# Eight-core MLA attention block with a quantised gated FFN: int8 weights, scales broadcast on chip, resident activations and dequantisation issued one group ahead in the last stage

### Which function is being tuned?

```python
xn = _layernorm(x)                                  # x: (4, 2048, 4096) f32
s  = attention(xn)                                  # 32 heads, latent KV, causal, then @ w_out
# quantised linear: O = 4096 outputs, G = 32 groups of GS = 128 inputs
w = qweight.astype(float32) * scales + scaled_zeros # (4096, 32, 128), qweight in 0..15
g = silu(einsum('bsi,oi->bso', xn, w.reshape(4096, 4096)) + bias)
x = x + s * g
```

### What was edited?

The weights are held in HBM as int8 instead of int32, and the scales as one row of 4,096 f32 for each block instead of a copy for each partition. In the last stage the row is loaded into one partition and broadcast by eight fp32 matmuls with a column of ones; VectorE copies each result to bf16 and makes the multiply that GpSimd made. The int8 tile has two buffers. The normalised activations (8 MB) are loaded once and stay in SBUF, for which attention constants are freed earlier. The work goes in 16 groups of two blocks with both row halves at once, and the dequantisation of group g+1 is issued ahead of the matmuls of group g. The residual add takes 512 columns in one instruction instead of four times 128, and x and the output are laid out for one load and one store a block.

```diff
@@ -116,11 +116,10 @@
     d["wout_t"] = _tile2(inp["L0_attn_w_out"], 128, 128)
     q = inp["L0_ffn_qweight"].reshape(4096, 4096)
     qT = q.T
-    d["q_tiled"] = _tile2(qT, 128, 128).astype(np.int32)
+    d["q_tiled"] = _tile2(qT, 128, 128).astype(np.int8)
     sc = inp["L0_ffn_scales"].reshape(32, 128, 32)
-    sc = sc.transpose(0, 2, 1)[:, None]
-    d["scales_bc"] = np.ascontiguousarray(
-        np.broadcast_to(sc, (32, 128, 32, 128)))
+    d["sc_rows"] = np.ascontiguousarray(
+        sc.transpose(0, 2, 1).reshape(32, 4096))
     d["zT"] = np.ascontiguousarray(
         inp["L0_ffn_scaled_zeros"].reshape(4096, 32).T)
     d["bias_r"] = np.ascontiguousarray(
@@ -154,8 +153,8 @@
     own = _own_rows(h)
     xo = np.ascontiguousarray(x[b][own])
...
-        sa_keys = [("sa_scr", ob, th) for ob in range(32) for th in range(2)]
         with ExitStack() as ph:
             pe = ph.enter_context
-            qcb_i = [pe(nc.sbuf_tensor(f"qcb_i{i}", [128, 32 * 128], I32)) for i in range(1)]
-            qcb_bf = [pe(nc.sbuf_tensor(f"qcb_bf{i}", [128, 4096], BF16)) for i in range(1)]
+            xn_res = pe(nc.sbuf_tensor("xn_res", [128, 32 * NT], BF16))
+            w_grp = [pe(nc.sbuf_tensor(f"w_grp{i}", [128, 2 * 4096], BF16)) for i in range(2)]
+            qcb_i8 = [pe(nc.sbuf_tensor(f"qcb_i8{i}", [128, 4096], mybir.dt.int8)) for i in range(2)]
+            qcb_bf = pe(nc.sbuf_tensor("qcb_bf", [128, 4096], BF16))
             s_ob = [pe(nc.sbuf_tensor(f"s_ob{i}", [128, 4096], BF16)) for i in range(2)]
-            w_grp = [pe(nc.sbuf_tensor(f"w_grp{i}", [128, 4 * 4096], BF16)) for i in range(2)]
-            xnj = [pe(nc.sbuf_tensor(f"xnj{i}", [128, 1024], BF16)) for i in range(4)]
-            s_sl = [pe(nc.sbuf_tensor(f"s_sl{i}", [128, 2048], BF16)) for i in range(2)]
-            x_oh = [pe(nc.sbuf_tensor(f"x_oh{i}", [128, 2048], F32)) for i in range(2)]
-            g8 = pe(nc.sbuf_tensor("g8", [128, 8 * 512], BF16))
+            sc_row = pe(nc.sbuf_tensor("sc_row", [1, 4096], F32))
+            s_sl = [pe(nc.sbuf_tensor(f"s_sl{i}", [128, NT], BF16)) for i in range(2)]
+            x_bk = [pe(nc.sbuf_tensor(f"x_bk{i}", [128, NT], F32)) for i in range(2)]
+            g8 = [pe(nc.sbuf_tensor(f"g8_{i}", [128, NT], BF16)) for i in range(2)]
             m_tile = [pe(nc.sbuf_tensor(f"m_tile{i}", [128, 512], BF16)) for i in range(2)]
-            out_sb = [pe(nc.sbuf_tensor(f"out_sb{i}", [128, 2048], F32)) for i in range(2)]
+            out_sb = [pe(nc.sbuf_tensor(f"out_sb{i}", [128, NT], F32)) for i in range(2)]
             psD = [pe(nc.psum_tensor(f"psD{i}", [128, 512], F32)) for i in range(4)]
-            ps_trD = [pe(nc.psum_tensor(f"ps_trD{i}", [128, 512], BF16)) for i in range(2)]
+            ps_bc = [pe(nc.psum_tensor(f"ps_bc{i}", [128, 512], F32)) for i in range(2)]
+            ps_tr = [pe(nc.psum_tensor(f"ps_tr{i}", [128, 512], BF16)) for i in range(2)]
...
-            def dequant(og, bb):
-                gbk = og * 4 + bb
-                sl = bb % 2
-                b.step("Y", lambda e, gbk=gbk: e.dma_start(
-                    out=qcb_i[0][:].rearrange("p (j n) -> p j n", j=32),
-                    w=[("qcb_i",)], dma="qcb0")
-                b.step("G", lambda e, gbk=gbk, sl=sl: e.dma_start(
-                    out=s_ob[sl][:].rearrange("p (j n) -> p j n", j=32),
-                    in_=scales_bc_d[gbk]),
-                    w=[("s_ob", sl)], dma=f"sob{sl}")
-                b.step("S", lambda e: e.copy(qcb_bf[0][:], qcb_i[0][:]),
-                       r=[("qcb_i",)], w=[("qcb_bf",)])
-                b.step("G", lambda e, og=og, bb=bb, sl=sl: e.tensor_mul(
-                    w_grp[og % 2][:, bb * 4096:(bb + 1) * 4096], qcb_bf[0][:], s_ob[sl][:]),
-                    r=[("qcb_bf",), ("s_ob", sl)], w=[("w_grp", og % 2, bb)])
-
-            for og in range(8):
-                for bb in range(4):
-                    dequant(og, bb)
...
+            for jc in range(4):
+                b.step("Y", lambda e, jc=jc: e.dma_start(
+                    out=xn_res[:].rearrange("p (j n) -> p j n", j=32)[:, jc * 8:(jc + 1) * 8, :],
+                    in_=xn_scr[:].rearrange("(j p) n -> p j n", p=128)[:, jc * 8:(jc + 1) * 8, :]),
+                    r=["xn_scr"], w=[("xn_res", jc)], dma=f"xr{jc}")
+
+            def dequant(gbk):
+                buf = gbk % 2
+                wg = (gbk // 2) % 2
+                b.step("Y", lambda e, gbk=gbk, buf=buf: e.dma_start(
+                    out=qcb_i8[buf][:].rearrange("p (j n) -> p j n", j=32),
                     in_=q_tiled[gbk]),
+                    w=[("qcb_i8", buf)], dma=f"qc{buf}")
+                b.step("G", lambda e, gbk=gbk: e.dma_start(
+                    out=sc_row[:], in_=sc_rows_d[gbk:gbk + 1, :]),
+                    w=[("sc_row",)], dma="sc")
+                for h8 in range(8):
+                    pb = h8 % 2
+                    b.step("T", lambda e, h8=h8, pb=pb: e.matmul(
+                        ps_bc[pb][:], ones_row_f[:],
+                        sc_row[:, h8 * 512:(h8 + 1) * 512],
+                        start=True, stop=True),
+                        r=["ones_row_f", ("sc_row",)], w=[("ps_bc", pb)])
+                    b.step("V", lambda e, buf=buf, h8=h8, pb=pb: e.tensor_copy(
+                        s_ob[buf][:, h8 * 512:(h8 + 1) * 512], ps_bc[pb][:]),
+                        r=[("ps_bc", pb)], w=[("s_ob", buf, h8)])
+                b.step("S", lambda e, buf=buf: e.copy(qcb_bf[:], qcb_i8[buf][:]),
+                       r=[("qcb_i8", buf)], w=[("qcb_bf",)])
+                b.step("V", lambda e, buf=buf, wg=wg, gbk=gbk: e.tensor_tensor(
+                    w_grp[wg][:, (gbk % 2) * 4096:(gbk % 2) * 4096 + 4096],
+                    qcb_bf[:], s_ob[buf][:], ALU.mult),
+                    r=[("qcb_bf",)] + [("s_ob", buf, h8) for h8 in range(8)],
+                    w=[("w_grp", wg, gbk % 2)])
+
+            dequant(0)
+            dequant(1)
+            for g in range(16):
+                wg = g % 2
+                if g + 1 < 16:
+                    dequant(2 * (g + 1))
+                    dequant(2 * (g + 1) + 1)
+                for i in range(2):
+                    gbk = 2 * g + i
+                    b.step("Y", lambda e, gbk=gbk, i=i: e.dma_start(
+                        out=s_sl[i][:], in_=sa_scr[gbk * 128:(gbk + 1) * 128, :]),
+                        w=[("s_sl", i)], dma=f"sl{i}")
+                    b.step("Y", lambda e, gbk=gbk, i=i: e.dma_start(
+                        out=x_bk[i][:].rearrange("p (tc o) -> p tc o", tc=8),
+                        in_=x_blk[gbk]),
+                        w=[("x_bk", i)], dma=f"xb{i}")
+                    for th in range(2):
+                        pb = i * 2 + th
+                        b.step("T", lambda e, gbk=gbk, th=th, pb=pb: e.matmul(
+                            psD[pb][:], zT_sb[:, gbk * 128:gbk * 128 + 128],
                             colsumsT[0:32, th * 512:th * 512 + 512],
                             start=True, stop=False),
                             r=[d_key(zT_sb)] + cs_keys,
+                            w=[("psD", pb)], tok=False)
+                for j in range(32):
+                    for i in range(2):
+                        for th in range(2):
+                            pb = i * 2 + th
+                            qlast = (j == 31 and i == 1 and th == 1)
+                            b.step("T", lambda e, wg=wg, i=i, j=j, th=th, pb=pb: e.matmul(
+                                psD[pb][:],
+                                w_grp[wg][:, i * 4096 + j * 128:i * 4096 + j * 128 + 128],
+                                xn_res[:, j * NT + th * 512:j * NT + th * 512 + 512],
                                 start=False, stop=(j == 31)),
+                                r=[("w_grp", wg, i), ("xn_res", j // 8)],
+                                w=([("psD", q) for q in range(4)] if qlast
+                                   else [("psD", pb)]),
+                                tok=(th == 1),
+                                reg_r=([d_key(zT_sb)] + cs_keys
+                                       + [("xn_res", jc) for jc in range(4)]
+                                       + [("w_grp", wg, 0), ("w_grp", wg, 1)]) if qlast else None)
+                for i in range(2):
+                    gbk = 2 * g + i
+                    for th in range(2):
+                        pb = i * 2 + th
+                        b.step("S", lambda e, gbk=gbk, i=i, th=th, pb=pb: e.activation(
+                            g8[i][:, th * 512:th * 512 + 512],
+                            psD[pb][:], AF.Silu, bias=bias_sb[:, gbk:gbk + 1]),
+                            r=[("psD", pb), d_key(bias_sb)], w=[("g8", i, th)])
+                for i in range(2):
+                    gbk = 2 * g + i
+                    for th in range(2):
+                        mb = th
+                        b.step("V", lambda e, i=i, th=th, mb=mb: e.tensor_tensor(
```

(66 more changed lines are left out.)

### What does the profiler show before the change?

The page is one execution under the profiler, slowest core; times in us unless marked ns, Lnnn a source line. Parts: engine busy times, 40 slices in busy tenths (PEclk is TensorE's granted clock), DMA queues, the critical chain, the costliest instruction groups (busy, mean ns, idle before and its releaser), DMA issues.

```text
span 5132.6 us, 48109 instructions; the slowest of 8 cores (5072.9 to 5132.6 us)
## 1 busy us (share of the span) xinstructions
PE 3681.7 (72%) x16712; PEld 1487.4 (29%) x16712; DVE 1204.5 (23%) x1752; ACT 905.9 (18%) x1468; POOL 331.3 (6%) x182
## 2 busy tenths in 40 slices
PE   3663788898888988889888898889965324542354
PEld 3652342232222322323222232234432111221122
DVE  3456213321333213332233321300000000000000
ACT  0000002232322322223232232300000111011100
POOL 0000000000000000000000000000011221122111
PEclk8775788888888988988888898899987666776677
DMA  5223531000000000000000000044445654456544
GB/s 147 97 83 117 129 59 31 14 14 8 6 14 14 14 9 6 14 14 14 9 5 14 14 1 1 1 94 91 95 115 146 179 167 143 146 169 172 169 135 147
DMA packets 133119, 361.34 MB, mean 70 GB/s; under 512 B 10488, under 2 KB 92536, under 8 KB 113664
## 3 DMA queue, kind: packets, MB, share of 16 engines
q0 software_dynamic: 20592, 111.97, 12.5%
q1 hardware_dynamic: 42672, 179.18, 10.0%
q10 hardware_dynamic: 69632, 67.13, 4.3%
HBM read 436.63 MB, written 33.55 MB: 92 GB/s over the span
## 4 chain that ended last, share of the span: by engine, by line
PE 66%; DMA 10%; DVE 9%; POOL 5%; ACT 5%; issue 4%; SPq 0%; DVEq 0%; ACTq 0%; POOLq 0%; PEldq 0%
PE psC L916 9%; PE psD L1004 8%; PE ps_stB L822 6%; DMA s_ob<-scales_bc 5%; PE ps_sumB L861 5%; POOL w_grp L969 5%; PE ps_stB L829 4%; PE ps_outB L856 4%; PE poolB L760 4%; PE poolB L674 4%; PE poolB L766 4%; PE ps_cq L564 4%; PE ps_kv L448 3%; PE poolB L723 2%; PE ps_sumB L802 2%
## 5 line engine op out<-in xcount | busy, mean ns | idle before, releaser
L1004 PE MATMUL psD<-xnj,w_grp 128*128 128x512 bf16 x2048 | 480.1, 398 | 640.2 <-DMA xnj<-xn_scr 590.0
L853 ACT ACTIVATE PT<-ps_stB 128x512 bf16<-128x512 f32 x768 | 458.1, 597 | 1337.8 <-PE ps_stB L829 1148.8
L1004 PEld LDWEIGHTS psD<-xnj,w_grp 128*128 128x128 bf16 x2048 | 206.0, 101 | 916.5 <-issue 699.2
L916 PE MATMUL psC<-oT,wout 128*128 128x512 bf16 x2048 | 444.5, 380 | 16.1 <-DMA wout<-wout_t 16.1
L822 PE MATMUL ps_stB<-qnope,kn 128*128 128x512 bf16 x768 | 354.8, 462 | 47.7 <-ACT rb_sb L879 47.7
L829 PE MATMUL ps_stB<-qrx,k_ropeX 67*128 67x512 bf16 x768 | 354.9, 462 | 0.0
L856 PE MATMUL ps_outB<-PT,v_grp 128*128 128x512 bf16 x768 | 334.2, 435 | 28.3 <-ACT PT L853 24.8
L881 DVE TENSOR_TENSOR oT<-ps_outB,rb_sb 128x512 bf16<-128x512 f32 x64 | 44.3, 691 | 1289.6 <-ACT rb_sb L879 1289.6
L777 DVE TENSOR_REDUCE mcol<-poolB 128x1 f32<-128x1024 f32 x256 | 313.4, 1225 | 132.6 <-PE poolB L766 129.4
L861 PE MATMUL ps_sumB<-PT,ones_col 128*1 128x512 bf16 x768 | 323.3, 421 | 0.0
L760 PE MATMUL poolB<-kn,qnope 128*128 128x512 bf16 x768 | 294.4, 383 | 37.2 <-DVE mcol L777 13.8
(11 more groups left out here) (96 smaller groups left out, 2915.5 us busy)
## 6 DMA issues: line engine op xcount, KB each, us to landing
qcb_i<-q_tiled SPq DMA_DIRECT2D x32, 2048.0 KB, 10.5
xnj<-xn_scr ACTq DMA_DIRECT2D x256, 256.0 KB, 3.1
xa<-x_full SPq DMA_DIRECT2D x16, 2048.0 KB, 8.2
wout<-wout_t POOLq DMA_DIRECT2D x32, 1024.0 KB, 12.9
s_ob<-scales_bc POOLq DMA_DIRECT2D x32, 1024.0 KB, 10.3
xaq<-x_own SPq DMA_DIRECT2D x8, 2048.0 KB, 8.0
x_oh<-x_oh_t SPq DMA_DIRECT2D x16, 1024.0 KB, 14.2
out_own<-out_sb SPq DMA_DIRECT2D x64, 256.0 KB, 2.6
```

The lines of the kernel that those rows point to most:

```text
L853: b.step("S", lambda e, c=c, bank=bank: e.activation(PT[bank][:], ps_st[bank][:], AF.Exp, scale=SCALE), r=[("st", bank)], w=[("PT", bank)])
L916: b.step("T", lambda e, K=K, ob=ob, th=th, pb=pb: e.matmul(psC[pb][:], wout_cb[ob % 4][:, K * 128:(K + 1) * 128], oT[:, K * NT + th * 512: ...
L1004: b.step("T", lambda e, og=og, j=j, bb=bb, jb=jb, jh=jh: e.matmul(psD[bb][:], w_grp[og % 2][:, bb * 4096 + j * 128:bb * 4096 + j * 128 + 128],
```

### How fast was the old version?

| | |
|---|---|
| time, median of 3 | 5105.26 us (5098.24 to 5117.52) |
| the profiled execution | 5134.19 us; span 5132.6 us, slowest of 8 cores (5072.9 to 5132.6) |
| PE, share of the span | 3681.7 us, 72% |
| DVE / ACT / POOL | 1204.5 us (23%) / 905.9 us (18%) / 331.3 us (6%) |
| PE busy in tenths, 40 slices | 3663788898888988889888898889965324542354 |
| HBM | 436.63 MB read, 33.55 MB written |

### What happened to the run time?

Run time went down by 3.5%.

| | before | after |
|---|---|---|
| time, median | 5105.26 us ahead of the change; 5113.37 us beside it | 4934.74 us (4931.22 to 4934.74 in the five runs that are compared) |
| ratio | | 0.9652, 95% interval 0.9621 to 0.9683 |
| profiled span, slowest core | 5132.6 us | 4929.2 us |
| last stage, first load to the end, slowest core | 1321.1 us | 1144.5 us |
| PE / DVE / POOL busy | 3681.7 / 1204.5 / 331.3 us | 4094.5 / 1424.8 / 76.4 us |

The kernel became 3.5% faster. Forecast were 4835 us and a range of 4720 to 4950: direction and range held, the gain, 170.5 us, came out at a little under two thirds of the forecast 270. In some executions one die ran at a lower clock and took longer, and the comparisons leave those out.

The account below looks back on a forecast made before the run. A serial chain, not TensorE, was taken to bound the last stage. Start 57 us, fifteen pairs of 64 us and a last of 43 us make 1060 against 1321 us, 261 less: 4835 us predicted, range 4720 to 4950.

Parts of the forecast that it names:

- The bound before: Last stage, gated FFN product: bound by a serial chain, not TensorE; a four-block round takes 166.5 us, its matmuls 56 us.
- Broadcasts in TensorE's order: Last stage: the 16 fp32 scale broadcasts a pair stand in TensorE's own order, so they are not hidden.
- the broadcast: Last stage: two buffers alternate between matmul and 683 ns VectorE copy, about 1.0 us each, 16 us a pair.
- the low clock: Last stage: part of each pair runs at the low clock after a pause, 3 us a pair.
- unlikely other outcome: Last stage: clock low throughout, broadcasts and matmuls cost double, pair 108 us, kernel about 5530 us; slower given 0.04.
- The tail: Output tail of a pair in the last stage: four 417 ns multiplies, transposes and an add, about 9.5 us.
- the wait for the second row and the later weight landing: Each pair of the last stage: 5 us more for the single scale row's second load and later weight landing.
- product and zero-point terms: Each pair of the last stage: 128 matmuls take 28 us at full clock, the zero-point terms 2 us.
- The start: Start of the last stage: about 57 us for 8 MB of activations and the first two blocks.
- the last pair: End of the last stage: a last pair without dequantisation, 43 us.
- Issuing ahead: Last stage: the next pair's dequantisation goes ahead of this pair's matmuls; only broadcasts called not hidden, no separate price.
- The other side: Last stage: one-row broadcasts and pauses leave the clock low throughout, stage 1750 us, kernel about 5530 us; slower given 0.04.

### Why was the prediction right in direction and its gain half as large again as the measured one?

**Outcome and cause.** The kernel went from 5105.26 to 4934.74 us (ratio 0.9652). The main cause is in the last stage. There TensorE used to stand 39.7 us for each two blocks while GpSimd's multiplies of 7.9 us and the scale loads of about 10.4 us took turns behind weight loads and casts. In the changed kernel it makes 28 us of fp32 broadcast matmuls, which spread the scales over the partitions, and waits 2.8 us instead. The dequantisation thus stayed on the path that sets the end, in a shorter form: 30.8 us for 39.7. Another 4.2 us of a pair came from the tail, 11.7 to 7.5 us, where one add of 692 ns stands for four of 292 ns; that part is read from the two traces and was not run by itself. Over the stage the mean pair went from 1321.1 / 16 = 82.6 us to 70.0, which is 201 us for 16 pairs. Some 19 us go back at the start, where the first four blocks' dequantisation hides behind nothing and takes 81 us in the place of the 61.6 us that two pairs' 30.8 make. The sum is 182 us; the stage gained 1321.1 - 1144.5 = 177 on the two slowest cores. With core 0's figures for before (81.3 us a pair, a stage of 1301.7) it gained 158, and the 170.5 us of the whole kernel lie between.

**The bound before was named rightly.** The prediction held that a serial chain and not TensorE limits the stage. Loading the scales a block ahead in the kernel before, and nothing else, brought about 5050 us from 5105. It brought no more because weight loads, casts and a streamed activation load, at 234 GB/s in all, then made the chain: they stood close behind as a limit, which the prediction did not say.

**Broadcasts in TensorE's order are not hidden: right, and the largest fact of the case.** The prediction put the 16 broadcasts of a pair in full into TensorE's time. With the scales loaded instead, the changed kernel took 4470 to 4475 us and the pair 39.6 us. The placement on TensorE gives away 460 us, more than twice what the change gained. The rest of the change (int8 weights, resident activations, multiplies on VectorE, issuing ahead, the new tail) together is thus worth some 630 us; of its parts only issuing ahead was run by itself.

**The term that was mis-sized is the broadcast: forecast 1.0 us each and 16 us a pair, measured 1.75 us and 28 us.** The forecast had its price from the attention stage, whose broadcasts have the same form, and from the copy of 683 ns behind each. There the two records of a broadcast last 587 to 662 ns and overlap, 1.09 us in all, and the granted clock is 1.00:

```profile
3119.07:3120.17 1.10, 1.09 (x2) 0.26 (x2) 0.00 (x0) 0.00 (x0) 0.00 (x0) 1.00 0.00 0
```

That price was about right for the full clock and wrong for the clock that the broadcasts have here. At 0.50 (1.2 GHz) the records start 0.85 us apart, two to a broadcast, so that TensorE and not the hand-over between the buffers sets the pace; and the clock stays at 0.50 through broadcasts in which TensorE is busy for 13.99 of 13.99 us. The forecast counted the low clock as 3 us on the product alone, and on the broadcasts only in its unlikely other outcome, with everything doubled. With the same fp32 broadcasts spread over 128 rows, 127 of them zeros, the clock rose to 1.00, a broadcast took 1.0 us, as forecast, and the kernel 4785 us. With a bf16 row, whose broadcast leaves one record instead of two, it took 4741 us, the clock still at 0.50. The first 5 us of the product run at 0.50 as well, but that is not the broadcasts' doing: with the scales loaded and no broadcasts, one product's first 5.25 us had 0.53.

The Trainium skill, page "TensorE: Matmul & The Clock Gate", section "Part 1: The HAM clock gate", says that the gate follows how busy the array has lately been. By that rule the clock should have risen in the broadcasts. The trace disagrees, with busy as the profile counts it: with one row, busy for 13.99 of 13.99 us, the clock stayed at 0.50; with 128 rows it rose about 5 us after the first broadcast of a pair.

**Smaller terms.** The tail was put at 9.5 us and takes 7.5; the wait for the second row and the later weight landing at 5 us, and takes 2.8; product and zero-point terms at 33 us, and take 31. Together they give back 6 of the 12 us that the broadcasts overran. The pair came to 70 us instead of 64, 90 us more for the fifteen pairs with a dequantisation. The start took 50 us (81 without the second pair's 30.8) for the forecast 57, and the last pair 45 for 43. Together that is what the stage missed, 1144.5 for 1060 us. The forecast time was also not quite its own sum: 5105 less the 261 us that it found is 4844 us, and it said 4835.

**Issuing ahead.** The prediction counted the dequantisation issued a group ahead as hidden but for the broadcasts, without a price of its own. With it undone the changed kernel took 4958 us, 25 us more; with it undone where the scales come by a load, 4742 to 4786 us, about 275 us more. An order of issue that lets ScalarE and VectorE run ahead is worth only what does not stand in TensorE's own queue.

**The other side, a clock low throughout and 5530 us, did not come.** Its reason, that one-row matmuls leave the clock low, held for the broadcasts, which ran at 0.50; but the products ran at 1.00 from 5 us after their start. That the time stayed within the range, 15 us from its upper end, is in part luck: had the smaller terms come as forecast, fifteen pairs would have been 6 us longer each, which by estimate makes 5025 us.

### What carries over to other kernels?

When work is moved off a load onto TensorE, price it in TensorE's own order and at the clock that it will itself produce; a one-row matmul is the case where busy and fast differ. Work issued ahead is hidden only if no part of it sits in the queue of the engine it is to be hidden behind. And ask what stands second behind a serial chain: in the kernel before it was the loads, after a gain of 1%.

### What did the runs show of the hardware that was not expected?

- Granted clock: 0.50 through 14.0 us of uninterrupted one-row fp32 matmuls, and through one-row bf16 matmuls (busy 8.85 of 18.33 us); with the 128-row form it rose to 1.00 about 5 us after a pair's first broadcast, although 127 rows held zeros.
- A one-row fp32 matmul of 512 columns leaves two records. At the 0.50 clock they start 853 ns apart and eight matmuls take 14.0 us, 1.75 us each; one in the attention stage, at 1.00, took 1.09 us. The bf16 one leaves a single record of 587 ns in the mean, at 0.50.
- Loading one scale row into one partition took 2.08 us (16 KB, f32) in a stretch with 8 GB/s in all and 5.69 us (8 KB, bf16) in one with 305 GB/s: the smaller row took longer beside other loads.
- ScalarE's cast of 128 x 4096 to bf16 took 3604 ns from int32 and 3604 ns from int8. The smaller type paid in the load alone, 10.5 us to 5.9 us in the median from issue to landing, with less other traffic beside it.
